# Four of a block's record vectors turned by DMA through DRAM, seven by VectorE

## The diff under test

In blocks 1 to 15 VectorE no longer turns three of the four input vectors and the decay. GpSimd makes these four within its first 26 operations (the decay of both tokens goes to a third row of `fbuf`), SyncE stores them to DRAM with 16 transfers in pieces of 64 bytes, and loads them back in the turned order, the chunks 0 to 15 once the block before is through its first half, the chunks 16 to 31 at its end. VectorE waits for each half before its chunk 0 and 16. The order of `rec_in` goes from (chunk, vector, 16) to (vector, chunk, 16). Block 0 is turned by VectorE as before.

```diff
--- before.py
+++ after.py
@@ -72,9 +72,14 @@
...
 PREP_FROM_LATE, PREP_DONE_LATE = 10, 31
-LAY = CH + 2 * NV + 1
+LAY_FIRST = CH + 2 * NV + 1
+LAY = CH + NV + 1
 LAY_KEPT = LAY + 2 * CH
-KC_SLOTS = W_COL, K_COL, V_COL, E_COL, XK_COL = range(5)
+KC_SLOTS = W_COL, K_COL, V_COL, XK_COL, E_COL = range(5)
+EARLY = NV
+EARLY_READY = 26
+EARLY_MOVES = EARLY * B
+HALF = NCH // 2
 EXPERTS = range(NE)
@@ -184,7 +189,7 @@
...
         vec = sb("vec", [P, CH, 5, D])
-        fbuf = sb("fbuf", [P, CH, D])
+        fbuf = sb("fbuf", [P, CH + 1, D])
         qbuf = sb("qbuf", [P, CH, D])
@@ -193,7 +198,7 @@
...
         coef = sb("coef", [P, CH, H, NV])
-        rec_in = sb("rec_in", [P, NCH, NV, HD])
+        rec_in = sb("rec_in", [P, NV, NCH, HD])
         rec_out = sb("rec_out", [P, NCH, HD, NV])
@@ -204,6 +209,7 @@
...

+        early_rows = nc.dram_tensor("early_rows", (EARLY, B, H, NCH * HD), F32, kind="Internal").ap()
         ps = ctx.enter_context(nc.psum_tensor("ps", [P, 8, 512], F32))
...
@@ -235,7 +241,7 @@
...
             acc_sb warm rows_done scattered xg_in turn_ps xg_sb up_ps gelu_done y_ps y_sb y_stored
-            y_complete gathered combined rows_zeroed""".split())
+            y_complete gathered combined rows_zeroed early_out early_in0 early_in1""".split())
         expert_in, expert_used = (expert_in0, expert_in1), (expert_used0, expert_used1)
@@ -269,7 +275,7 @@
...

-            return sb_at * LAY + (max(sb_at - KEEP, 0) * (LAY_KEPT - LAY) if isinstance(sb_at, int) else 0)
+            return sb_at and LAY_FIRST + (sb_at - 1) * LAY + max(sb_at - KEEP, 0) * (LAY_KEPT - LAY)

@@ -322,6 +328,28 @@
...
                 load_expert((i + 2) % NE)
+
+            def early_vectors(sb_at):
+
+                if sb_at > 1:
+                    sp.wait_ge(early_in1, (sb_at - 1) * 64)
+                sp.wait_ge(prep_pool, prep_before(sb_at) + EARLY_READY)
+                for b in range(B):
+                    rows = slice(b * NCH, (b + 1) * NCH)
+                    for kind, src in enumerate((vec[rows, 0, XK_COL], vec[rows, 0, E_COL], vec[rows, 1, XK_COL], fbuf[rows, CH])):
+                        sp.dma_start(early_rows[kind, b].rearrange("h (n d) -> n h d", n=NCH),
+                                     src.rearrange("n (h d) -> n h d", h=H)).then_inc(early_out, 16)
+                sp.wait_ge(early_out, sb_at * (EARLY_MOVES * 16))
+                early_records(sb_at, 0, early_in0)
+
+            def early_records(sb_at, half, done):
+
+                sp.wait_ge(step_done, (sb_at - 1) * (NCH * STEP) + 2 + (half + 1) * (HALF * STEP))
+                chunks = slice(half * HALF, (half + 1) * HALF)
+                for dst, kind in ((rec_in[:, 0:EARLY - 1, chunks], slice(0, EARLY - 1)), (rec_g[:, chunks].unsqueeze(1), slice(EARLY - 1, EARLY))):
+                    src = early_rows[kind].rearrange("c b h n -> (b h) c n")[:, :, half * (HALF * HD):(half + 1) * (HALF * HD)]
+                    for v in range(2):
+                        sp.dma_start(dst[v:P:2].rearrange("q c n d -> q c (n d)"), src).then_inc(done, 16)

@@ -351,6 +379,7 @@
...

+                first = p * R + 1
                 xt(0)
@@ -358,15 +387,25 @@
...
                         next_tile(load)
+                    if first < NSB:
+                        early_vectors(first)
                     for e in rest[-1:]:
                         used(f, e)
+                    if first < NSB:
+                        early_records(first, 1, early_in1)
                     outputs(0)
...
                         store_tile(f)
-                    for e in EXPERTS[1:6]:
+                    for e in EXPERTS[1:3]:
                         used(m, e)
+                    if first + 1 < NSB:
+                        early_vectors(first + 1)
+                    for e in EXPERTS[3:6]:
+                        used(m, e)
+                    if first + 1 < NSB:
+                        early_records(first + 1, 1, early_in1)
                     if f is None:
@@ -381,16 +420,24 @@
...
                 used(f, LATE + 1)
+                if m is not None:
+                    early_vectors(first)
                 used(f, LATE + 2)
+                if m is None:
+                    early_vectors(first)
+                early_records(first, 1, early_in1)
                 outputs(0)
...
                 used(m, 0)
+                early_vectors(first + 1)
                 if f is not None:
                     store_tile(f)
-                for e in EXPERTS[1:4]:
+                for e in EXPERTS[1:3]:
                     used(m, e)
+                early_records(first + 1, 1, early_in1)
+                used(m, 3)
                 outputs(1)
@@ -836,8 +883,9 @@
...
                 act.wait_ge(xf1_sb, at * 2 + 2 * CH)
-                if later(sb_at):
-                    act.wait_ge(block_laid, laid_before(sb_at))
+                act.wait_ge(block_laid, laid_before(sb_at))
+                if sb_at > 1:
+                    act.wait_ge(early_out, (sb_at - 1) * (EARLY_MOVES * 16))
                 fn(beta[:, :, :], graw[:, :, :], ACT.Sigmoid).then_inc(fq_sb, 1)
@@ -1224,7 +1272,9 @@
...
                        lambda: tt(heads(k), heads(k), by_head(hsum[:, 1]), ALU.mult),
-                       lambda: tt(fk[:, :], fbuf[:, :], k, ALU.mult),
+                       lambda: tt(vec[:, 1, XK_COL], vec[:, 1, K_COL], fbuf[:, 0], ALU.mult),
+                       lambda: tt(fbuf[:, CH], fbuf[:, 1], fbuf[:, 0], ALU.mult),
+                       lambda: tt(fk[:, :], fbuf[:, 0:CH], k, ALU.mult),
                        lambda: tt(zp[:, :], fk[:, :], k, ALU.mult),
@@ -1233,6 +1283,7 @@
...
                        lambda: tt(heads(e), heads(zp[:, :]), by_head(hsum[:, 3]), ALU.mult)]
+                assert len(ops) == EARLY_READY
                 if kept:
@@ -1244,11 +1295,9 @@
...
                                 *halved(coef[:, 1, :, 2 * j:2 * j + 2].rearrange("p h v -> p v h"))]
-                ops += [lambda: tt(vec[:, 1, XK_COL], vec[:, 1, K_COL], fbuf[:, 0], ALU.mult),
-                        lambda: tt(vec[:, 1, E_COL], vec[:, 1, E_COL], fbuf[:, 0], ALU.mult),
-                        lambda: tt(fbuf[:, 1], fbuf[:, 1], fbuf[:, 0], ALU.mult)]
+                ops += [lambda: tt(vec[:, 1, E_COL], vec[:, 1, E_COL], fbuf[:, 0], ALU.mult)]
                 if kept:
-                    ops += [lambda: tt(qbuf[:, :], qbuf[:, :], fbuf[:, :], ALU.mult)]
+                    ops += [lambda: tt(qbuf[:, :], qbuf[:, :], fbuf[:, 0:CH + 1:CH], ALU.mult)]
                 assert len(ops) == prep_of(sb_at), len(ops)
@@ -1588,7 +1637,7 @@
...
                 after()
-                then(tt(fk[:, :], fbuf[:, :], k, ALU.mult))
+                then(tt(fk[:, :], fbuf[:, 0:CH], k, ALU.mult))
                 after()
@@ -1610,7 +1659,7 @@
...
                 then(tt(vec[:, 1, E_COL], vec[:, 1, E_COL], fbuf[:, 0], ALU.mult))
-                then(tt(fbuf[:, 1], fbuf[:, 1], fbuf[:, 0], ALU.mult))
+                then(tt(fbuf[:, CH], fbuf[:, 1], fbuf[:, 0], ALU.mult))
                 dve.wait_ge(kv_sb, CH)
@@ -1628,10 +1677,11 @@
...
                     nc.vector.transpose(vrec[:, :, i].rearrange("p n v -> p v n"), vec[:, i, V_COL].rearrange("p (g v) -> p v g", v=HV)).then_inc(block_laid, 1)
-                across(rec_g[:, :, :], by_d(fbuf[:, CH - 1]))
-                for i in range(CH):
-                    for kind in range(2):
-                        across(rec_in[:, :, 2 * i + kind], by_d(vec[:, i, (XK_COL, E_COL)[kind]]))
+                if sb_at == 0:
+                    across(rec_g[:, :, :], by_d(fbuf[:, CH]))
+                    for kind in range(EARLY - 1):
+                        across(rec_in[:, kind], by_d(vec[:, kind // 2, (XK_COL, E_COL)[kind % 2]]))
+                across(rec_in[:, NV - 1], by_d(vec[:, 1, E_COL]))
                 for i in range(CH):
@@ -1661,6 +1711,10 @@
...
                 for c in range(NCH):
+                    if sb_at and c == 0:
+                        dve.wait_ge(early_in0, sb_at * 64)
+                    if sb_at and c == HALF:
+                        dve.wait_ge(early_in1, sb_at * 64)
                     at = base + c * STEP
@@ -1668,7 +1722,7 @@
...
                            SE[:, old, cols, 0:HD].unsqueeze(1).to_broadcast([P, NV, HC, HD]),
-                           rec_in[:, c].unsqueeze(2).to_broadcast([P, NV, HC, HD]), ALU.mult).then_inc(step_done, 1)
+                           rec_in[:, :, c].unsqueeze(2).to_broadcast([P, NV, HC, HD]), ALU.mult).then_inc(step_done, 1)
                     for h in range(2):
```

More of the change, by code:

```diff
@@ L229, in decoder_layer @@
          expert_used0, expert_used1, acc_ps, acc_sb, warm, rows_done, scattered, xg_in, turn_ps, xg_sb, up_ps,
-         gelu_done, y_ps, y_sb, y_stored, y_complete, gathered, combined, rows_zeroed) = map(sem, """
+         gelu_done, y_ps, y_sb, y_stored, y_complete, gathered, combined, rows_zeroed, early_out, early_in0, early_in1) = map(sem, """
```

## The program it belongs to

```python
def step(S, inp):                      # one token; S is (batch, head, 16, 16)
    qt, kt, vt, at, gft = inp          # a = -k * sigmoid(x @ Wg); k has unit norm in each head
    bs1 = jnp.einsum('bhk,bhkv->bhv', kt, S)
    S1 = S + at[..., :, None] * bs1[..., None, :]
    S2 = jnp.exp(gft)[..., None] * S1
    bs2 = jnp.einsum('bhk,bhkv->bhv', kt, S2)
    S3 = S2 + at[..., :, None] * bs2[..., None, :] + kt[..., :, None] * vt[..., None, :]
    return S3, jnp.einsum('bhk,bhkv->bhv', qt, S3)
...
_, o = jax.lax.scan(step, S0, (q, k, v, a, log_f))     # over 1024 tokens
z = jnp.zeros_like(o)
out = jnp.stack([z, z, o], axis=2).reshape(B, 3 * N, H, HD)[:, -N:]
...                                                    # gate, norm, projection
x = _layernorm(x + attention(x))                       # the recurrence above
x = _layernorm(x + cross_attention(x, ctx, mask))      # 77 keys, 16 heads
x = _layernorm(moe(x))   # x + 2 shared experts + the 2 best of 8 routed ones, 256 -> 1024 -> 256
```

## The kernel as it stood

| | |
|---|---|
| time, median of 3 | 2326.63 us (2315.87 to 2326.91) |
| the profiled execution | 2309.44 us, span 2307.7 us |
| VectorE busy | 2008.3 us, 87% |
| TensorE busy | 1757.8 us, 76% |
| GpSimd busy | 1178.5 us, 51% |
| ScalarE busy | 689.5 us, 30% |
| TensorE's mean granted clock | 0.859 |
| SyncE's DMA queue (q1) | 140874 packets, 194.46 MB, 25.1% of 16 engines' span |
| chain that ended last | VectorE 53%, TensorE 22%, GpSimd 10%, issue 7%, ScalarE 6%, DMA 2% |

### Its profile

The page is one execution under the profiler, slowest core; times in us unless marked ns, Lnnn a source line. Parts: engine busy times, 40 slices in busy tenths (PEclk is TensorE's granted clock), DMA queues, the critical chain, the costliest instruction groups (busy, mean ns, idle before and its releaser), DMA issues.

```text
span 2307.7 us, 33779 instructions
## 1 busy us (share of the span) xinstructions
PE 1757.8 (76%) x10406; PEld 1336.9 (58%) x10406; DVE 2008.3 (87%) x5727; ACT 689.5 (30%) x1377; POOL 1178.5 (51%) x1477
## 2 busy tenths in 40 slices
PE   5268888998799879988998340177887699967993
PEld 3145767676667666766677320154575467755682
DVE  7999999999999999999999998999999999932000
ACT  3133244323432343234323110162222722233120
POOL 2445354565466546654675469474594665323203
PEclk8569999999999999998999765567998679977997
DMA  7101332434233433342345120000345023530353
GB/s 253 56 1 60 118 134 76 147 120 138 102 115 125 144 98 113 133 144 83 109 148 170 52 95 16 21 1 0 105 140 179 1 76 135 202 105 21 108 188 103
DMA packets 175119, 238.65 MB, mean 103 GB/s; under 512 B 28658, under 2 KB 148075, under 8 KB 174955
## 3 DMA queue, kind: packets, MB, share of 16 engines
q1 hardware_dynamic: 140874, 194.46, 25.1%
q10 hardware_dynamic: 27936, 25.44, 3.4%
q0 software_dynamic: 6144, 16.79, 2.3%
HBM read 202.09 MB, written 33.16 MB: 102 GB/s over the span
## 4 chain that ended last, share of the span: by engine, by line
DVE 53%; PE 22%; POOL 10%; issue 7%; ACT 6%; DMA 2%; SPq 0%; POOLq 0%; ACTq 0%; DVEq 0%; PEldq 0%
DVE ps L1696 11%; DVE ps L1677 10%; DVE prod L1669 7%; DVE terms L1684 7%; PE ps L693 4%; DVE terms L1679 4%; PE ps L684 3%; PE ps L629 2%; PE ps L620 2%; DVE rec_out L1623 2%; PE ps L566 2%; DVE rec_in L1623 2%; DVE oprod L1649 2%; ACT eT L927 1%; PE ps L577 1%
## 5 line engine op out<-in xcount | busy, mean ns | idle before, releaser
L1696 DVE TENSOR_REDUCE ps<-terms 128x64 f32<-128x320 f32 x1024 | 453.6, 493 | 0.0
L1677 DVE TENSOR_REDUCE ps<-prod 128x16 f32<-128x272 f32 x1024 | 402.3, 443 | 0.0
L1684 DVE TENSOR_TENSOR terms<-ps,rec_out 128x256 f32<-128x256 f32 x1024 | 386.5, 424 | 0.0
L1669 DVE TENSOR_TENSOR prod<-ps,rec_in 128x256 f32<-128x256 f32 x1024 | 385.5, 423 | 0.0
L684 PE MATMUL ps<-xg,fc 128*128 128x128 f32 x2848 | 349.9, 283 | 28.4 <-PE ps L693 11.9
L684 PEld LDWEIGHTS ps<-xg,fc 128*128 128x128 f32 x2848 | 339.3, 198 | 50.1 <-issue 42.5
L693 PE MATMUL ps<-pj,hT 128*128 128x256 f32 x1424 | 335.0, 389 | 33.3 <-ACT hT L1006 33.3
L693 PEld LDWEIGHTS ps<-pj,hT 128*128 128x128 f32 x1424 | 266.2, 192 | 86.5 <-ACT hT L1006 53.0
L620 PE MATMUL ps<-xtf,fc 128*128 128x512 f32 x512 | 244.7, 616 | 6.9 <-ACT hT L954 3.6
L629 PE MATMUL ps<-pj,hT 128*128 128x256 f32 x1024 | 238.8, 384 | 0.0
L629 PEld LDWEIGHTS ps<-pj,hT 128*128 128x128 f32 x1024 | 196.2, 192 | 57.6 <-issue 34.4
(11 more groups left out here) (257 smaller groups left out, 3062.7 us busy)
## 6 DMA issues: line engine op xcount, KB each, us to landing
fc<-in_wfcT SPq DMA_DIRECT2D x80, 1024.0 KB, 5.0
pj<-in_wpT SPq DMA_DIRECT2D x80, 1024.0 KB, 7.9
xg_rows<-in_rows ACTq DMA_DIRECT2D x105, 128.0 KB, 2.1
out_rows<-y ACTq DMA_DIRECT2D x89, 128.0 KB, 5.6
in_rows<-o_rows SPq DMA_DIRECT2D x2, 2176.0 KB, 17.5
out_rows<-o_rows SPq DMA_DIRECT2D x2, 2176.0 KB, 18.0
xtp<-in_xT SPq DMA_DIRECT2D x32, 128.0 KB, 2.6
xin<-in_x SPq DMA_DIRECT2D x8, 512.0 KB, 7.0
```

The source lines that it names most:

```text
L1669: tt(prod[:, c % PLACED, :, cols, 0:HD], SE[:, old, cols, 0:HD].unsqueeze(1).to_broadcast([P, NV, HC, HD]), rec_in[:, c].unsqueeze(2).to_b ...
L1677: red(SE[:, old, cols, HD:EH].rearrange("p v n -> p n v"), prod[:, c % PLACED, :, cols, 0:HD + 1], AX.X, ALU.add).then_inc(step_done, 1)
L1684: tt(terms[:, cols, :, 0:NV], SE[:, old, cols, HD:EH].unsqueeze(2).to_broadcast([P, HC, HD, NV]), rec_out[:, c].unsqueeze(1).to_broadcast( ...
L1696: red(SE[:, new, cols, 0:HD], terms[:, cols, :, 0:NV + 1], AX.X, ALU.add).then_inc(step_done, 1)
```

## Forecast, written ahead of the run

VectorE, running the recurrence, was taken to bound the kernel up to about 2020 us, TensorE the last 285 us or so. 2326.6 - 61 (transposes) + 12 (waits, late weights) = 2278 us, 8 in 10 between 2252 and 2322.

## Measured

The kernel now needs 1.5% less time.

The changed kernel takes 2287.28 us (2284.91 to 2289.55), the kernel before beside it 2321.25 us: a ratio of 0.9854, 95% interval 0.9819 to 0.989. That is 34 us less, where 2278 us had been forecast, 49 us less.

A forecast was written before the change was run, and what follows sets the result against it.

The forecast's parts named there:

- The direction: The whole kernel: faster with chance 0.76, within half a per cent 0.11, slower 0.13.
- the price of a transpose: Start of blocks 1 to 15: three transposes at 1.020 us and one at 1.000 go, 15 x 4.06 = 61 us less.
- 12 us off: Whole kernel: 12 us of the gain lost to small waits in some blocks and expert weights up to 20 us late.
- about 10 us in 120 as free: TensorE during the recurrence: about 10 us in 120 free beyond its waits, to take up late expert weights.
- The tail: The last 285 us or so, which hang on TensorE: moves forward whole.
- the fit: Middle block: stores of 10 to 20 us and a 4 us load fit into about 29 us before the next block's first step.
- their price: SyncE's queue, each block: 512 extra packets an engine take 10 to 20 us, the load 4 us.
- the case that it named against itself: 64-byte pieces cost 0.1 us each, 51 us a block against 29; first step waits some 25 us; about 2390 us with half that wait.

## Looking back

### Why the time fell, and why by less than forecast

**The direction and its cause were right.** VectorE bounds the recurrence, four of its eleven transposes a block went, and the time fell by 34 us, from 2321 to 2287 us. With the transfers kept and the transposes put back, the kernel took 2324 us beside 2317: the whole gain is VectorE's shorter layout. The main cause of the outcome is this: VectorE's work in the recurrence fell by 52 us, and some 18 of them came back as waits, mostly for TensorE, which the quicker VectorE now catches up with.

**The step that failed first: the price of a transpose.** The prediction took about 1.02 us each from their durations, 4.06 us a block and 61 us for 15 blocks. But consecutive transposes overlap. This is VectorE's timeline at the start of block 3, of the kernel before and of the changed one (start, us, instruction, idle time before it):

```profile
377.10 1.25 DVE L1630 STREAM_TRANSPOSE vrec<-vec 128x256 f32<-128x256 f32 x2
378.19 1.08 DVE L1623 STREAM_TRANSPOSE rec_g<-fbuf 128x512 f32<-128x512 f32 x1
379.07 3.73 DVE L1623 STREAM_TRANSPOSE rec_in<-vec 128x512 f32<-128x512 f32 x4
382.61 3.75 DVE L1623 STREAM_TRANSPOSE rec_out<-vec 128x512 f32<-128x512 f32 x4
...
393.79 1.29 DVE L1409 TENSOR_TENSOR x<-ps,x 128x512 f32<-128x512 f32 x2 [1.15 <-PE ps L577]
```

```profile
370.73 1.19 DVE L1679 STREAM_TRANSPOSE vrec<-vec 128x256 f32<-128x256 f32 x2
371.83 0.99 DVE L1672 STREAM_TRANSPOSE rec_in<-vec 128x512 f32<-128x512 f32 x1
372.69 3.74 DVE L1672 STREAM_TRANSPOSE rec_out<-vec 128x512 f32<-128x512 f32 x4
...
391.77 1.29 DVE L1458 TENSOR_TENSOR x<-ps,x 128x512 f32<-128x512 f32 x2 [9.07 <-PE ps L624]
```

The four of rec_in start at 379.07 and the next group at 382.61: 3.54 us for four, 0.885 each, though each is recorded with 1.02. What stands ahead of rec_out in the layout went from 382.61 - 377.10 = 5.51 us to 372.69 - 370.73 = 1.96 us. That is 3.55 us less, and 15 blocks give 53 us. VectorE's busy time over the recurrence fell by 51.9 us. The term was 9 us too large.

**The second: what VectorE meets once it is quicker.** This is the main cause of the shortfall. The prediction took 12 us off for waits on the transfers and for weights that come late. It had noted that TensorE is 96 to 100 of 120 us busy and counted about 10 us in 120 as free, for which it named no line; so TensorE's own work counted for nothing. In the lines above VectorE begins block 3 at 370.73 instead of 377.10, 6.4 us ahead, and when it is ready for the addition x <- ps, x it is 10 us ahead: at 391.77 - 9.07 = 382.70 us instead of 393.79 - 1.15 = 392.64. The addition needs the attention's last product, and starts at 391.77 instead of 393.79: 2 us ahead. The rest is the 9.07 us of waiting for TensorE. TensorE got to the four products of that sum at 382.0 instead of 387.6 us, only 5.6 us ahead, since it still had a tile's routed experts to work off, and took 9.8 us for them instead of 6.2, as its granted clock fell in between.

Four traces show the two causes apart. These are the stretches of the four products, of the kernel before, of the one with the transfers and all eleven transposes, of the changed kernel without its transfers, and of the changed kernel (us, then busy us and instructions of TensorE, its weight loads, VectorE, ScalarE and GpSimd, TensorE's granted clock, DMA share, GB/s):

```profile
387.50:393.80 6.30, 6.30 (x25) 3.99 (x25) 5.15 (x17) 0.20 (x1) 0.00 (x0) 1.00 0.98 338
```

```profile
385.70:395.50 9.80, 9.80 (x25) 5.82 (x24) 7.38 (x21) 0.20 (x1) 0.00 (x0) 0.60 0.81 280
```

```profile
384.00:390.30 6.30, 6.30 (x25) 3.96 (x25) 0.44 (x2) 0.20 (x1) 0.00 (x0) 1.00 1.02 336
```

```profile
381.90:391.70 9.80, 9.80 (x24) 5.77 (x24) 0.80 (x3) 0.20 (x1) 0.00 (x0) 0.61 0.83 281
```

With eleven transposes TensorE begins the products 5.1 us (in the second trace 7.4 us) before VectorE is ready for their sum, and VectorE waits 1.15 us at a granted clock of 1.00 and 2.41 us at 0.60. With seven it begins them only 0.4 to 0.7 us before, and VectorE waits 5.87 us at 1.00 and 9.07 at 0.61. So TensorE's backlog alone is enough for a large wait, without transfers and at the full clock, and the fall of the clock adds to it: of the 7.9 us by which the wait grew in the profiled pair, 4.3 are the lost head start (5.1 to 0.7 us) and 3.6 the slower products (6.2 to 9.8 us). Block 3 as a whole took 127.1 us after the change and 121.9 before it, though its layout is 3.5 us shorter.

With the like waits at the attention's other sums and at the routing (3.2, 4.1, 5.2 and 5.1 us in the blocks 3, 6, 9 and 14) VectorE's whole idle time over the recurrence came to 57.7 us against 34.5 before. That took back 23 of the 52 us in the profiled execution, 18 of them in waits for TensorE, directly or through ScalarE. How much comes back differs between executions: in the profiled execution of the kernel without transfers it was 3 us. But in the ratio over four executions the kernel without transfers gained 35 us (27 to 43), so some 17 of the 52 were lost with no transfer in it.

**The tail moved less than whole.** It grew from 287.8 to 296.5 us in the profiled pair. The last outputs' store landed 3.2 us later (VectorE waited 10.0 us for it instead of 6.8), an expert's weights having been issued 0.9 us ahead of it, at 1991.0 us. The changed kernel without its transfers has the same order and a wait of 10.2 us, so this part is not theirs. And in the attention the granted clock was 0.57 from 2047 to 2054 us, where the like stretch before the change had 0.87, and VectorE waited 22.4 us for xtf instead of 19.4. The traces of the kernel without transfers and of the one with transfers and eleven transposes have 19.5 us there, so this part need not come from the change. The whole tail was 292.5 us long in the first of these two and 289.0 in the second: some 4 of the 9 us seem to go with the shorter layout.

**The transfers: the fit was right, their price was too high.** The prediction had them fit before the next block's first step, and took 12 us off for them and for late weights. The kernel with the transfers and all eleven transposes took 6 us more (0 to 12) than the one before, and the changed kernel without them had a ratio of 0.9849 against 0.9854, 1 us. So a few us are theirs, at most 12. VectorE never waited for a load itself. One other cost shows: in block 14 their loads stood in SyncE's queue ahead of a store of the outputs, for which VectorE waited 3.4 us; without transfers it waited nothing. In a middle block SyncE issued the first store at 588.23 us and the loads at 601.36, which land 2.8 us after their issue, and the first step came at 615.45. An extra packet held an engine of the queue for (0.308 x 2287.8 - 0.251 x 2307.7) x 16 / 144000 = 0.014 us on average. The prediction reckoned 10 to 20 us for 512 of them on an engine, 0.02 to 0.04 each, and in the case that it named against itself 0.1. At 0.014 they come to 7 us (an estimate), yet the stores took 13 us, within the forecast's range but for another reason: SyncE was issuing them for 11.4 of the 13.1 us, 0.5 us and more each. The Trainium skill ("DMA: Bandwidth & Descriptors", Specifications) warns that under 512 bytes a transfer loses rate. Here the stores and the first loads together took 18 us for 1 MB (16 x 32 KB and 2 x 192 + 2 x 64 KB), some 58 GB/s (an estimate), slow beside the 280 GB/s and more that all queues together moved in the stretches above, and harmless with 27 us to spend. How much of the slowness is the size of the pieces and how much SyncE's issuing, no run here shows.

The two errors went the same way: 61 - 12 = 49 us were forecast, and 52 less some 18 measured, so 9 of the missing 15 us are the price of a transpose and 6 the waits. Within the 12 us there was luck: they were meant for the transfers and for late weights, which cost less, and covered part of the waits for TensorE, which had no term. The range of 2252 to 2322 us held the time, but neither term had the right size.

What stays open: how much of the whole give-back is the clock and how much TensorE's backlog, which is split only for block 3. Over 19 executions of the kernel before, the granted clock went from 0.848 to 0.860 and the time from 2332 to 2310 us, the slower ones at the lower clock as a rule, so executions of one kernel differ by as much as the whole give-back. With half of the routed experts' first matmuls left out on both sides the difference was 43 us instead of 34, but the granted clock fell from 0.86 to 0.83 at the same time and the intervals overlap.

### What to carry to other kernels

Price a run of like instructions by the distance of their starts in the timeline, not by their recorded durations times their number. Before an engine's saving is booked whole, look for the points where it takes in another engine's results and ask how long it waits there now; here the other engine was 77 per cent busy over the recurrence, a wait of 1 us already showed, and only 34 of 52 us came through. Moving work to the DMA queue cost a few us here, since its data were ready 27 us ahead of their use; what it did cost showed where another store stood behind it in the same queue.

### What the runs showed of the hardware

- 3.54 us for four transposes of 128x512 that are recorded with 1.02 us each: each starts 0.885 us after the one before, so the records overlap by some 0.14 us.
- 144000 packets more (284874 against 140874), most of 64 bytes, held an engine of the queue for about 0.014 us each.
- A block without attention work became shorter by 3.4 us (115.2 to 111.8), which is the layout alone: the vectors 2 KB apart instead of 64 bytes cost nothing that shows.
- The recorded mean of one instruction is no measure of such a change: the steps' operation on rec_in has 423 ns before and 413 after, but 444 in the changed kernel without transfers, while its blocks without attention work are as long (111.7 us).
- The 24 matmuls of one sum of the attention took 6.2 us at a granted clock of 1.00 (two traces) and 9.8 us at 0.60 or 0.61 (two others).
- Less work did not make TensorE quicker in proportion: with 1222 matmuls fewer in the recurrence its mean granted clock was 0.83 instead of 0.86 (0.819 to 0.830 over ten executions of the whole kernel, against 0.848 to 0.860 over 19).
